# Expert products in column strips, token sums by accumulating DMAs, and experts that begin at step 18

### Which function is being tuned?

```python
scores = jnp.einsum('bihd,bjhd->bhij', q, k) / jnp.sqrt(jnp.float32(D_K))
scores = scores + jnp.transpose(bias, (2, 0, 1))[None]     # bias = rel_bias[clip(i - j + 128, 0, 256)]
attn = jax.nn.softmax(scores, axis=-1)
out = jnp.einsum('bhij,bjhd->bihd', attn, v).reshape(B, S, D) @ W_out + b_out
...
gout = xt @ Wg.T                                           # xt = xn.reshape(-1, 128)
topv, topi = jax.lax.top_k(gout, 2)
w = jax.nn.softmax(topv, axis=-1)
g = jnp.einsum('th,efh->etf', xt, W1) + b1[:, None, :]
v = jnp.einsum('th,efh->etf', xt, W2) + b2[:, None, :]
eo = jnp.einsum('etf,ehf->eth', jax.nn.silu(g) * v, W3) + b3[:, None, :]
moe = jnp.einsum('eth,te->th', eo, comb)                   # comb: the two weights, 0 elsewhere
...
return x + attention(xn) + moe(xn)
```

### Which lines change?

- The expert products go out as four products of 32 columns each with a tile position, where one product of 128 columns went before. The tokens are loaded by four DMAs that put 32 x 32 blocks in turned order, and VectorE's transpose inside such blocks finishes what TensorE's transpose did.
- W3 and b3 are no longer all in SBUF: each tile loads those of its expert into a ring of four.
- A scattered row has two more columns, the token's number and the weight. They come back with each tile in a small DMA (`meta`).
- The expert's result is multiplied by the weight and added to `sum_dram` by one indirect accumulating DMA per tile on GpSimd's queue. `sum_dram` starts as x plus the output bias, and is loaded back into `x_sb` in four pieces after the last tile. The stores to `yslot_dram`, the 32 gathers and the additions on VectorE (`add_experts`) are gone.
- Values are saved compactly for all heads, nine columns a head, and their bias is added once per batch. `place_v` in every iteration is gone. Attention reads 32 columns that overlap the heads that follow.
- Half of the normalising after attention moves from VectorE to GpSimd.
- The expert tiles begin at step 18, not 13. The hardware loop is unrolled.

```diff
-MOE_FIRST = 13
-LOOP = (2, 6)
+MOE_FIRST = 18
...
             def load_tokens(m, r):
-                sp.dma_start(xtok[:, r, :], xslot_dram[ds(m * P, P), :]).then_inc(tok_loaded[r], 16)
+                rows = xslot_dram[ds(m * P, P), :]
+                if going(m, METAS):
+                    sp.wait_ge(summed, 16 * (m - METAS + 1))
+                sp.dma_start(meta[:, m % METAS, :], rows[:, D:XCOLS]).then_inc(tok_loaded[r], 16)
+                for b in range(P // 32):
+                    sp.dma_start(xtok[32 * b:32 * (b + 1), r, :].rearrange("j (a i) -> j a i", i=32),
+                                 rows[:, 32 * b:32 * (b + 1)].rearrange("(a j) i -> j a i", j=32)).then_inc(tok_loaded[r], 16)
...
+            def load_output_weights(m, r):
+                e = sp.value_load(expert_i[0:1, ds(m, 1)], min_val=0, max_val=EXPERTS - 1)
+                if going(m, RING):
+                    sp.wait_ge(y_done, m - RING + 1)
+                sp.dma_start(w3_ring[:, r, :, :], w3_t[:, ds(e, 1), :, :].rearrange("p e f d -> p (e f) d")).then_inc(w3_loaded[r], 16)
+                sp.dma_start(b3_ring[0:PARTS, r, :], b3_dram[:, ds(e, 1), :].rearrange("a e d -> a (e d)")).then_inc(w3_loaded[r], 16)
...
-                if going(m, DRAIN):
-                    sp.dma_start(yslot_dram[ds((m - DRAIN) * P, P), :], ytok[:, r, :]).then_inc(y_stored[r], 16)
+                if going(m, -1):
+                    load_output_weights(m + 1, buffer_of(g, -1, RING))
...
+                if s == MOE_FIRST + ETILES + DRAIN:
+                    sp.wait_ge(summed, 16 * ETILES)
+                    for n in range(NCH):
+                        sp.dma_start(x_sb[:, CT * n:CT * (n + 1), :], sum_view[:, CT * n:CT * (n + 1), :]).then_inc(sum_loaded[n], 16)
...
-            def place_v(it, jp):
-                for j2 in range(2):
-                    pool.tensor_tensor(v_aug[:, 2 * jp + j2, :, 0:DK], src[:, j2], bias, ALU.add).then_inc(v_placed, 1)
+            def add_value_bias(n):
+                dst = v_heads[:, CT * n:CT * (n + 1), :, 0:DK]
+                bias = bv_sb[:].rearrange("p (h d) -> p h d", d=DK)
+                pool.wait_ge(v_saved, n + 1)
+                for t in range(CT):
+                    pool.tensor_tensor(dst[:, t], dst[:, t], bias, ALU.add).then_inc(v_placed, 1)
...
+            def sum_tile(m):
+                pool.wait_ge(y_saved, m + 1)
+                if m >= 1:
+                    pool.wait_ge(summed, 16 * m)
+                pool.indirect_dma_start(out=sum_dram, out_offset=bass.IndirectOffsetOnAxis(ap=meta[:].bitcast(I32)[:, m % METAS, 0:1], axis=0),
+                                        in_=ytok[:, m % RING, :], in_offset=None, compute_op=ALU.add).then_inc(summed, 16)
...
-            for n in range(NCH):
-                next_values(ITERS - 2, n)
-                for t in range(CT * n, CT * (n + 1)):
-                    for k in range(TOPK):
-                        pool.indirect_dma_start(out=y_tok[:, k, t, :], out_offset=None, in_=yslot_dram,
-                                                in_offset=bass.IndirectOffsetOnAxis(ap=slot[:, k, t:t + 1], axis=0)
-                                                ).then_inc(y_gathered[n], 16)
...
-            def save_tile(m, g):
-                dve.wait_ge(tile_turned, m + 1)
-                dve.tensor_copy(xT[:, buffer_of(g, 0, 2), :], ps_xT).then_inc(tile_saved, 1)
+            def turn_tile(m, g):
+                dve.wait_ge(tok_loaded[r], 16 * (1 + P // 32) * (m // RING + 1))
+                dve.transpose(xT[:, buffer_of(g, 0, 2), :], xtok[:, r, :]).then_inc(tile_turned, 1)
...
                 for f in range(GV // P):
-                    last = mm(ps[:, GV_BANK, f * P:(f + 1) * P], w12_ring[:, r, f * P:(f + 1) * P],
-                              xT[:, buffer_of(g, 0, 2), :], start=True, stop=True)
+                    for strip in range(0, P, 32):
+                        last = mm(ps[strip:strip + 32, GV_BANK, f * P:(f + 1) * P], w12_ring[:, r, f * P + strip:f * P + strip + 32],
+                                  xT[:, buffer_of(g, 0, 2), :], start=True, stop=True, tile_position=(0, strip))
...
                 for f in range(FT):
-                    mm(ps_y, hid[:, buffer_of(g, 2, 2), f * P:(f + 1) * P], w3_sb[:, ds(e, 1), f, :].rearrange("p e d -> p (e d)"),
-                       start=(f == 0), stop=False)
-                mm(ps_y, twos[:], b3_sb[:, ds(e, 1), :].rearrange("p e f -> p (e f)"), start=False, stop=True).then_inc(y_done, 1)
+                    for strip in range(0, P, 32):
+                        mm(ps_y[strip:strip + 32, :], hid[:, buffer_of(g, 2, 2), f * P + strip:f * P + strip + 32],
+                           w3_ring[:, r, f, :], start=(f == 0), stop=False, tile_position=(0, strip))
+                for strip in range(0, P, 32):
+                    last = mm(ps_y[strip:strip + 32, :], twos[:, 0:32], b3_ring[:, r, :],
+                              start=False, stop=True, tile_position=(0, strip))
+                last.then_inc(y_done, 1)
```

More of the change, by code:

```diff
@@ L67 @@
 VROW = 32
+VW = DK + 1
+VCOLS = HEADS * VW + VROW - VW
 QSCALE = float(1.0 / DK ** 0.5)
@@ L81 @@
 ETILES = (TOK * TOPK + EXPERTS * (P - 1)) // P
-MOE_FIRST = 13
-LOOP = (2, 6)
-TURN = {(ITERS - 2, 3): 0, (ITERS - 2, 4): 1, (ITERS - 1, 5): 2}
-PROJECT = {(ITERS - 2, 6): 0, (ITERS - 2, 7): 1, (ITERS - 1, 7): 2}
-ADD = {(ITERS - 1, 2): 0, (ITERS - 1, 3): 1, (ITERS - 1, 4): 2}
+MOE_FIRST = 18
+TURN = {(ITERS - 2, 3): 0, (ITERS - 2, 4): 1, (ITERS - 1, 6): 2}
+PROJECT = {(ITERS - 1, 3): 0, (ITERS - 1, 4): 1, (ITERS - 1, 7): 2}
+ADD = {(ITERS - 1, 5): 0, (ITERS - 1, 6): 1}
 V_GROUP = PAIRS
@@ L92 @@
 X_SLOTS = ETILES
-Y_SLOTS = ETILES + RING
+XCOLS = D + 2
+METAS = GROUPS
 assert GROUPS % RING == 0 and HALVES == 2
-assert MOE_FIRST + DRAIN <= LOOP[0] * GROUPS and MOE_FIRST + ETILES >= LOOP[1] * GROUPS
+assert MOE_FIRST + ETILES + DRAIN < ITERS * GROUPS - PAIRS
 def far_is_delta(j, c):
@@ L135, in going @@
 def going(m, lag):
-    return not isinstance(m, int) or 0 <= m - lag < ETILES
+    return 0 <= m - lag < ETILES
 def buffer_of(g, lag, buffers):
@@ L164, in layer_kernel @@
         b3_dram = dram("b3_dram", [PARTS, EXPERTS, D], BF16)
-        xslot_dram = dram("xslot_dram", [X_SLOTS * P, D], F32)
-        yslot_dram = dram("yslot_dram", [Y_SLOTS * P, D], F32)
+        xslot_dram = dram("xslot_dram", [X_SLOTS * P, XCOLS], F32)
+        sum_dram = dram("sum_dram", [TOK + P, D], F32)
         x_sb = sb("x_sb", [P, TILES, D])
-        xn = sb("xn", [P, TILES, D])
+        xn_row = sb("xn_row", [P, TILES, XCOLS])
+        xn = xn_row[:, :, 0:D]
+        free_row = sb("free_row", [P, XCOLS])
+        meta = sb("meta", [P, METAS, 2])
         wqkv_sb = sb("wqkv_sb", [P, 3 * D])
@@ L173, in layer_kernel @@
         w12_ring = sb("w12_ring", [P, RING, GV])
-        w3_sb = sb("w3_sb", [P, EXPERTS, FT, D])
-        b3_sb = sb("b3_sb", [P, EXPERTS, D], BF16)
+        w3_ring = sb("w3_ring", [P, RING, FT, D])
+        b3_ring = sb("b3_ring", [P, RING, D], BF16)
         bqk_sb = sb("bqk_sb", [P, 2])
@@ L326, in layer_kernel @@
         tok_loaded = [sem(f"tok_loaded{i}") for i in range(RING)]
+        w3_loaded = [sem(f"w3_loaded{i}") for i in range(RING)]
         w12_loaded = [sem(f"w12_loaded{i}") for i in range(RING)]
-        tile_turned, tile_saved, gv_ready, tanh_ready = (
-            sem("tile_turned"), sem("tile_saved"), sem("gv_ready"), sem("tanh_ready"))
+        tile_turned, gv_ready, tanh_ready = sem("tile_turned"), sem("gv_ready"), sem("tanh_ready")
         gv_saved, hid_chain, hid_ready = sem("gv_saved"), sem("hid_chain"), sem("hid_ready")
         y_done, y_saved = sem("y_done"), sem("y_saved")
[L332 to L336, removed]
+        ids_ready, weights_ready, sum_stored, summed = sem("ids_ready"), sem("weights_ready"), sem("sum_stored"), sem("summed")
+        sum_loaded = [sem(f"sum_loaded{i}") for i in range(NCH)]
+        xb_ready, oT_ready, proj_ready, out_ready, out_stored = (
+            sem("xb_ready"), sem("oT_ready"), sem("proj_ready"), sem("out_ready"), sem("out_stored"))
         x_view = x.rearrange("b (t p) d -> p (b t) d", p=P)
         out_view = out.rearrange("b (t p) d -> p (b t) d", p=P)
+        sum_view = sum_dram[0:TOK, :].rearrange("(t p) d -> p t d", p=P)
         ds = bass.ds
@@ L454, in _ @@
             sp.wait_ge(zeros_ready, 1)
-            zero_row = hid[:, 0, 0:D].unsqueeze(1).broadcast_to([P, X_SLOTS, D])
-            sp.dma_start(xslot_dram.rearrange("(t p) d -> p t d", p=P), zero_row).then_inc(slots_clear, 16)
+            sp.dma_start(xslot_dram.rearrange("(t p) d -> p t d", p=P),
+                         free_row[:].unsqueeze(1).broadcast_to([P, X_SLOTS, XCOLS])).then_inc(slots_clear, 16)
+            sp.dma_start(sum_dram[TOK:TOK + P, :], free_row[:, 0:D]).then_inc(sum_stored, 16)
+            for n in range(NCH):
+                sp.wait_ge(xb_ready, n + 1)
```

(157 more changed lines are left out.)

48 lines of the change are left out of this document (24 added, 24 removed).

### What did one profiled run look like?

One profiled execution on the slowest core, in us unless ns is written; L12 is line 12 of the kernel. 1 busy time (PEld: TensorE's weight loads), 2 busy tenths in 40 slices (PEclk: granted clock), 3 DMA queues, 4 the chain that ended last, 5 costly groups with the idle time before them and its releaser, 6 DMA issues.

```text
span 394.0 us, 12071 instructions
## 1 busy us (share of the span) xinstructions
PE 362.0 (92%) x3881; PEld 173.4 (44%) x3882; DVE 250.5 (64%) x699; ACT 300.9 (76%) x524; POOL 190.5 (48%) x291
## 2 busy tenths in 40 slices
PE   4797999995699999999999999999999999995995
PEld 4476434222245545454545454545454553431333
DVE  7996865860077724884278724885268835775585
ACT  1556997996288887888788888888788889897580
POOL 8436107777734543454345433543345333777700
PEclk9989999999699999999999999999999999999799
DMA  5576996241233414334252423334143202234101
GB/s 160 126 199 171 289 331 227 89 155 53 73 117 89 127 55 117 95 104 113 58 138 84 126 56 101 112 79 138 45 134 95 70 22 72 80 86 109 48 13 55
DMA packets 47489, 43.47 MB, mean 110 GB/s; under 512 B 5862, under 2 KB 41254, under 8 KB 47310
## 3 DMA queue, kind: packets, MB, share of 16 engines
q1 hardware_dynamic: 44493, 38.16, 33.7%
q0 software_dynamic: 2048, 4.20, 3.6%
q10 hardware_dynamic: 912, 0.66, 0.6%
HBM read 31.09 MB, written 12.10 MB: 110 GB/s over the span
## 4 chain that ended last, share of the span: by engine, by line
PE 66%; POOL 14%; DVE 8%; issue 6%; ACT 4%; POOLq 0%; ACTq 0%; DVEq 0%
PE ps L1398 23%; PE ps L1308 20%; PE ps L1340 11%; POOL xslot_dram L636 8%; PE ps L1354 6%; POOL xn_cols L684 6%; ACT probs L778 3%; DVE xn L846 2%; PE ps L1212 2%; PE ps L1329 1%; POOL v_aug L612 1%; DVE st L824 1%; DVE probs L903 1%; DVE ps L957 1%; DVE absmax L909 1%
## 5 line engine op out<-in xcount | busy, mean ns | idle before, releaser
L778 ACT ACTIVATE probs<-ps 128x512 f32<-128x512 f32 x384 | 205.2, 606 | 36.7 <-DVE ps L957 27.9
L1398 PE MATMUL ps<-q_aug,k_aug 128*32 128x512 bf16 x2048 | 160.3, 386 | 4.6 <-issue 0.6
L1308 PE MATMUL ps<-probs,v_aug 128*32 128x512 f32 x1024 | 134.9, 605 | 13.0 <-POOL v_aug L612 12.3
L957 DVE SCALAR_TENSOR_TENSOR ps<-ps,ndelta,toep 128x256 f32<-128x256 f32 (+2 forms) x160 | 74.7, 513 | 48.3 <-PE ps L1398 47.9
L1398 PEld LDWEIGHTS ps<-q_aug,k_aug 128*32 128x32 bf16 x2048 | 46.1, 96 | 124.8 <-ACT probs L778 69.1
L782 ACT ACTIVATE probs<-ps 128x1024 f32<-128x1024 f32 x64 | 64.3, 1026 | 27.9 <-PE ps L1398 27.8
L957 DVE SCALAR_TENSOR_TENSOR ps<-ps,toep 128x384 f32<-128x384 f32 (+2 forms) x160 | 65.6, 451 | 27.8 <-PE ps L1398 27.5
L650 POOL TENSOR_TENSOR room<-room,gv_sb 128x256 f32<-128x256 f32 x39 | 29.1, 746 | 62.8 <-ACT room L786 62.8
L1308 PEld LDWEIGHTS ps<-probs,v_aug 128*32 128x32 f32 x1024 | 31.3, 111 | 37.4 <-issue 12.7
L612 POOL TENSOR_TENSOR v_aug<-v_all,bv_sb 128x32 f32<-128x32 f32 (+1 forms) x64 | 14.7, 254 | 63.9 <-PE ps L1308 62.0
L1340 PE MATMUL ps<-room,w_ring 128*128 128x128 f32 x312 | 45.2, 288 | 0.0
(11 more groups left out here) (139 smaller groups left out, 241.4 us busy)
## 6 DMA issues: line engine op xcount, KB each, us to landing
w_ring<-in_w_t SPq DMA_DIRECT2D x39, 256.0 KB, 2.8
q_aug<-parts_dram SPq DMA_DIRECT2D x144, 32.0 KB
k_aug<-parts_dram SPq DMA_DIRECT2D x48, 96.0 KB
toep<-ext_dram SPq DMA_DIRECT2D x4, 768.0 KB, 8.3
parts_dram<-room SPq DMA_DIRECT2D x8, 384.0 KB, 3.0
yslot_dram<-ytok SPq DMA_DIRECT2D x43, 64.0 KB
xslot_dram<-hid SPq DMA_DIRECT2D x1, 2496.0 KB, 11.2
room<-xslot_dram SPq DMA_DIRECT2D x39, 64.0 KB, 2.2
```

What stands on the lines that cost most here:

```text
L778: act.activation(p[:, j2 * CHUNK:(j2 + 1) * CHUNK], ps[:, 2 * (h % 2) + j2, :], ACT.Exp, scale=QSCALE).then_inc(probs_ready, 1)
L957: last = dve.scalar_tensor_tensor(s, s, less, table, ALU.add, ALU.add)
L1308: last = mm(ps[32 * h:32 * h + VROW, PV_BANKS[c], :], v_aug[:, j, h, :], probs[:, (g % 2) * HG + h, j2 * CHUNK:(j2 + 1) * CHUNK], start=(j ...
L1398: last = mm(ps[strip:strip + 32, 2 * (h % 2) + j2, :], k_aug[:, h, j * P + strip:j * P + strip + 32], q_aug[:, h, c * CHUNK:(c + 1) * CHUN ...
```

### How long did it take before?

| | before |
|---|---|
| median of three runs | 393.68 us (393.11 to 394.6) |
| the profiled execution's own time | 395.94 us |
| its span in the profile | 394.0 us |
| granted TensorE clock, mean share of full speed | 0.978 |
| TensorE busy | 362.0 us (92%) |
| ScalarE busy | 300.9 us (76%) |
| VectorE busy | 250.5 us (64%) |
| GpSimd busy | 190.5 us (48%) |
| DMA packets, MB moved | 47489, 43.47 |
| share of the chain that ended last: TensorE, GpSimd, VectorE, issue, ScalarE | 66%, 14%, 8%, 6%, 4% |

### What was expected?

The prediction took TensorE to bound the expert stretch before the change, and the SyncE queue to hold the step near 5.55 us after it: 394.0 - 12.3 - 41 x 0.02 = 381 us, range 363 to 397 us.

### Faster or slower?

The edit cost 16.5% of the run time.

The changed kernel is slower: 458.19 us (median of 4 runs, 457.0 to 459.87) against 393.39 us for the kernel before on the same chip. The ratio is 1.165, with a 95% interval of 1.160 to 1.170.

What follows compares the result with a forecast made beforehand.

Steps and rivals of the forecast that it cites:

- 12.3 us of waits for placed values: TensorE's total wait for GpSimd to place values, early and at the end; all 12.3 us counted as gain.
- strips and the moved transpose: Expert steps: hidden weight loads and VectorE's transpose save TensorE 0.3 to 0.6 us of 2.13 us per step.
- 6.3 us per step: SyncE queue in expert steps: eight issues, two expert-number reads and key and query loads, over today's 5.57 us.
- hold the step at 5.55 us: Expert steps: the SyncE queue keeps the step near 5.55 us, so TensorE's gain is mostly not collected.
- head start of three tiles: SyncE queue: loading three tiles ahead gives a head start worth a few us.
- 0.02 us per step: Gain per step collected over 41 steps with experts, entered in the sum as 41 x 0.02 us.
- The strongest way to end slower, 412 us: Expert steps: queue needs its full 6.3 us without head start, late keys stall attention; 41 x 0.73 us added.
- The accumulating DMA on GpSimd: Expert steps: about 1 us per step beside 2.2 us of products on GpSimd, which should fit.

### Why was the prediction wrong?

**What made the kernel slower.** Two things, each shown alone. The SyncE queue became the slowest engine in the expert tiles: its own time for a tile, with the key and query loads, is 6.87 us, against 5.57 us for a whole step before, and TensorE waited for what it issued. With the four token DMAs of a tile made one the kernel took 397.4 us, and with the two reads of the expert number left out 403.8 us, against 458.2 us. And a 0.4 us product moved to GpSimd stood behind 32 scatters, which stopped VectorE, ScalarE and TensorE for 26 us once; with it back on VectorE alone the kernel took 430.8 us. With the three edits together, the tokens then in larger packets, it took 355.6 us. The forecast was 381 us and the range ended at 397 us. The changed kernel took 458.2 us, and the kernel before 393.4 us.

**That the 12.3 us of waits for placed values would be gained: right.** With the product back on VectorE the parts ahead of and behind the tiles add up to 167.2 us, against 180.9 us before: 13.7 us less. That is a net figure, since attention also starts 4 us later than before, and the rest of these parts is shorter by 17.9 us. More direct is that TensorE's value products had 13.0 us of idle time ahead of them before and 0.7 us in the changed kernel.

**That strips and the moved transpose would take 0.3 to 0.6 us of TensorE's 2.13 us: right in kind, too small.** The experts' share of a step fell from 2.13 us to 4.85 - 4 x 0.86 = 1.41 us in the kernel with all three edits, so by 0.72 us. The 32 strip products with W1 and W2 take 0.87 us where eight full ones took 1.09 us, those with W3 0.44 us where four took 0.64 us, and the transpose of 0.12 us is gone; the last 0.18 us is not assigned. The changed kernel ran at this pace from its first tile to its fourth and in single steps after that, but its mean period was 6.87 us.

**That the SyncE queue would need 6.3 us per step: nearly right, and then not believed.** The queue's price was worked out as eight issues of 0.38 us, two reads of 0.96 us and the key and query loads. The measured period is 6.87 us: the token issues took about 0.47 us each from one to the next, and a single issue was now and then held for up to 1.9 us, which is 0.4 us per tile. The prediction then let the queue hold the step at 5.55 us, for cheaper unrolled reads and a head start of three tiles. This is the step that failed. The reads still took 0.93 and 0.76 us, against 0.96 us in the loop of the kernel before. And a head start is paid out once, not in each step: with a deficit of about 6.87 - 4.81 = 2.1 us per tile, the lead was gone at 171 us, when TensorE had started four of the 39 tiles. The wrong 0.02 us per step should have been 1.3 us: 38 x 1.29 = 49 us.

**The wait that was not seen: a mutual dependence laid across a long list.** The prediction credited the move of the values off GpSimd's list and did not ask what else the change put on it. The code of the changed kernel has both halves: `save_pv` waits for `o_normed`, and `normalise` comes after the scatters in GpSimd's code. The 32 scatters run from 67 to 109 us, 1.26 us apart, and the trace of the kernel before had them from 59 to 101 us. This wait of 26 us belongs to no term of the sum.

**The strongest way to end slower, 412 us,** named the queue without a head start and late keys. Both came: TensorE waited 16.2 us in all for key loads. It fell short by the wait in the front, 26 us, and by the queue's 0.57 us more per tile, 38 x 0.57 = 22 us: 412 + 26 + 22 = 460 us, against a span of 457.2 us.

**The accumulating DMA on GpSimd** was put at 1 us per step and took GpSimd 1.59 us (39 of them, 61.9 us). In the changed kernel it was off the path, as forecast. But its own time was the wrong measure: each waits until the one before has landed, which took 4.0 us (median), so they come at best about 4 us apart. That fitted into the 4.89 us per tile of the kernel with all three edits. In the kernel with one token DMA the chain went through three such landings for 12.9 us.

The Trainium skill, "DMA: Bandwidth & Descriptors", section "Issuing engines are not separate DMA queues", says that issuing from several engines saves only the sequencer's time, "which is usually small relative to the DMA itself". Here it was not small: four token DMAs took 1.86 us to issue and one landed in 1.9 us (median), and the sum of such times over a step set the pace. The Trainium skill's rule on the same page that small transfers should be made into larger ones (section "Rules for kernel authors") agrees with the 397.4 us of the kernel with one token DMA, for the issues saved rather than for bandwidth.

### What carries over to other kernels?

Add up the issuing engine's own time per period as for any other engine, reads of registers included: it appears in no busy column. What it needs over the pace of the others is lost in every period, and a head start pays for the first few only. Price a DMA that must wait for the one before it by its landing, not by its issue. When a small operation moves to a less busy engine, read what stands ahead of it in that engine's list at its first use, and who waits for it. A gain on the bounding engine is worth only what the next engine's price per period leaves of it.

### What did the runs show of the hardware?

- The time to issue a DMA from SyncE hardly followed its number of packets: 0.43 us (median) for 512 packets of 128 bytes and 0.43 us for a block of 32 partitions with 128 of them. Single issues of either kind took up to 1.9 us.
- An accumulating DMA of 128 rows of 512 bytes took GpSimd 1.59 us, and landed 4.0 us (median) after its issue, in the changed kernel.
- Reading one expert number and working out a DRAM address cost the queue 0.76 to 0.93 us in unrolled code, over twice the 0.36 us of the issue that it was for.
- TensorE's granted clock was 0.60 of full speed from 87 to 114 us, where it had 2.1 us of work, and 0.90 over the middle part of the changed kernel, against 1.00 in that part before and with all three edits. After a wait of 4.0 us the products ran at the lower level (1.2 GHz, a granted clock of 0.50): the 16 with W3 took 1.08 us at 178.61 us, and 0.61 us at 169.60 us at full clock. TensorE was busy for 211 us in that part, and for 185 us with all three edits, for the same products. So part of its busy share after waits is the lower clock and not more work. The clock did not set the period: TensorE was idle for 50 of the 262 us.
